# Attention and mixture of experts: late weights loaded later in the last batch, first block of the mixture prepared in attention

**Trace summary.** One profiled execution on the slowest core, in us unless ns is written; L12 is line 12 of the kernel. 1 busy time (PEld: TensorE's weight loads), 2 busy tenths in 40 slices (PEclk: granted clock), 3 DMA queues, 4 the chain that ended last, 5 costly groups with the idle time before them and its releaser, 6 DMA issues. The chain is left out here.

```text
span 2931.6 us, 43059 instructions
## 1 busy us (share of the span) xinstructions
PE 2591.9 (88%) x16032; PEld 1799.7 (61%) x16032; DVE 2269.5 (77%) x3931; ACT 1933.7 (66%) x3075; POOL 608.6 (21%) x424
## 2 busy tenths in 40 slices
PE   3788888888888967899999999999999999997997
PEld 2233333333323313688888888788788888886897
DVE  4577777667676656789889998999989988886555
ACT  1676766667676844566667666666767766665786
POOL 2012031211112111111121121211111121210476
PEclk8899989999898967899999999999999999999999
DMA  3552525254351631000000000000000000000442
GB/s 101 87 86 61 91 65 92 75 90 79 67 101 52 93 90 51 1 1 15 15 1 15 15 15 8 8 16 15 15 1 15 15 15 8 1 8 27 147 133 73
DMA packets 125634, 136.75 MB, mean 47 GB/s; under 512 B 17410, under 2 KB 105474, under 8 KB 125428
## 3 DMA queue, kind: packets, MB, share of 16 engines
q1 hardware_dynamic: 125428, 134.00, 20.1%
HBM read 87.56 MB, written 46.40 MB: 46 GB/s over the span
## 5 line engine op out<-in xcount | busy, mean ns | idle before, releaser
L491 ACT ACTIVATE probs<-psum_a 128x1024 f32<-128x1024 f32 (+3 forms) x768 | 601.1, 815 | 333.9 <-PE psum_a L807 329.6
L1487 PE MATMUL psum_f<-w,picked 128*128 128x256 f32 (+1 forms) x2304 | 712.3, 342 | 0.0
L1486 PE MATMUL psum_f<-w,picked 128*128 128x256 f32 x2304 | 617.4, 285 | 1.2 <-DVE picked L1306 1.2
L1487 PEld LDWEIGHTS psum_f<-w,picked 128*128 128x128 f32 x2304 | 444.5, 193 | 51.5
L567 DVE TENSOR_SCALAR probs<-probs 128x2048 f32<-128x2048 f32 (+3 forms) x320 | 304.0, 950 | 203.6 <-ACT probs L491 203.6
L807 PE MATMUL psum_a<-q_stack,k_stack 72*128 72x512 f16 (+3 forms) x1536 | 396.3, 349 | 56.3 <-ACT probs L491 35.0
L1486 PEld LDWEIGHTS psum_f<-w,picked 128*128 128x128 f32 x2304 | 445.1, 193 | 1.5 <-DVE picked L1306 1.5
L822 PE MATMUL psum_a<-probs,v 128*17 128x512 f32 (+3 forms) x3072 | 342.8, 520 | 10.6 <-DVE attn L579 5.9
L807 PEld LDWEIGHTS psum_a<-q_stack,k_stack 72*128 72x128 f16 x1536 | 100.6, 101 | 400.8 <-ACT probs L491 238.7
L1306 DVE TENSOR_TENSOR picked<-hid,masks 128x512 fp32r<-128x512 f32 x512 | 335.0, 714 | 10.0 <-PE psum_f L1487 6.8
L1127 ACT ACTIVATE gates<-psum_f 128x256 f32<-128x256 f32 (+1 forms) x384 | 186.4, 487 | 233.1 <-PE psum_f L1487 231.3
(11 more groups left out here) (289 smaller groups left out, 5408.2 us busy)
## 6 DMA issues: line engine op xcount, KB each, us to landing
heads_scratch<-kq_parts SPq DMA_DIRECT2D x64, 256.0 KB
k_stack<-heads_scratch SPq DMA_DIRECT2D x96, 128.0 KB
q_stack<-heads_scratch SPq DMA_DIRECT2D x96, 128.0 KB
x_in<-x_dram SPq DMA_DIRECT2D x8, 1024.0 KB, 5.5
x_res<-x_dram SPq DMA_DIRECT2D x16, 512.0 KB, 4.8
x_scratch<-y SPq DMA_DIRECT2D x16, 512.0 KB, 3.1
xs<-x_scratch SPq DMA_DIRECT2D x16, 512.0 KB, 3.9
xf_scratch<-xs SPq DMA_DIRECT2D x16, 512.0 KB, 2.9
```

Source lines behind the costliest of these rows:

```text
L491: act.activation(probs[:, s % PROB_SETS, 2 * u:2 * u + 2, q0:512], psum[:, 2 * u:2 * u + 2, q0:512], ACT.Exp, scale=exp_scale).then_inc(ex ...
L1486: pe.matmul(soft_out, x, cols[:, 1], start=start, stop=stop)
L1487: return pe.matmul(gate_out, x, cols[:, 2] if it == 0 else cols[:, 0::2], start=start, stop=stop)
```

**Starting point.**

- median of three: 2930.03 us (2920.26 to 2935.52)
- the profiled execution: 2933.28 us, span 2931.6 us
- PE (TensorE) busy: 2591.9 us, 88%
- DVE (VectorE) busy: 2269.5 us, 77%
- ACT (ScalarE) busy: 1933.7 us, 66%
- POOL (GpSimd) busy: 608.6 us, 21%
- DMA issued by the queue: 134.00 MB
- mean granted clock of TensorE: 0.936

**Task.**

```python
x = L0_attn_x                                   # (8, 1024, 256), f32
x = x + layernorm(attention(layernorm(x)))      # 16 heads, latent 64, rope, causal, clip at +-80
x = x + layernorm(mixture(layernorm(x)))
# mixture, for a block of rows xf (starts with v = 0):
probs = softmax(gelu(xf @ router_w1 + router_b1) @ router_w2 + router_b2); top 2 of 8 experts
for _ in range(2):
    ctx = concat(xf_now, v)                     # shared network and experts: gelu(ctx @ w1 + b1) @ w2 + b2
    a, b, g = split(ctrl)
    v_next = sigmoid(a) * v - softplus(b) * (x - mu);  x_next = x + 0.1 * sigmoid(g) * v_next
    halt = sigmoid(gelu(x @ halt_w1 + halt_b1) @ halt_w2 + halt_b2)   # blends old and new x and v
out = xf + integration_weight * (gelu(x @ refine_w1 + refine_b1) @ refine_w2 + refine_b2)
```

**Patch.** The late loads move from the end of window 6 into window 7, behind the store of the first output half; the ten splits move from tick 24 to tick 37 of that window. Twelve products of the raw weights with `mu` run on TensorE in ticks 36 to 41 of it, and VectorE adds them to the biases in tick 43. The last output half gets a buffer of its own, `y_last`. Rows of the mixture's first block are loaded in window 7 into the space of the values of batch 6, and get their statistics and normalisation in the last ticks of attention. The mixture loads the three other blocks (2, 3, 1) and starts with the transposes of block 0; its constant fills (`onehot`, `terms`, ones in `hid`) stand behind the first lower parts.

```diff
+    MEAN_TICK = (BATCH - 1) * STEPS + 36
+    MEAN_COLS = 6
+    job_at[MEAN_TICK + MEAN_COLS - 1] = ("MU", BATCH - 1, 0, 0)
+    SPLIT_TICK = MEAN_TICK + 1
+    X_FIRST_TICK = ALL_STEPS - 1
...
+        def y_of(b, half):
+            return late.y_last if (b, half) == (BATCH - 1, 1) else y
... (SyncE, attention)
                     load_residual(before, 0)
                     store_rows(before, 0)
                     load_residual(before, 1)
+                if w == BATCH - 1:
+                    sp.wait_ge(late_cleared, 1)
+                    for dst, src in late_loads:
+                        sp.dma_start(dst, src).then_inc(late_in, 16)
+                    sp.wait_ge(pv_done, STEPS * w)
+                    sp.dma_start(late.x_first[:], x1_dram.rearrange("(i t p) d -> i p t d", p=P, t=BT)[0]).then_inc(x_first_in, 16)
...
-                if after == BATCH - 1:
-                    sp.wait_ge(late_cleared, 1)
-                    for dst, src in late_loads:
-                        sp.dma_start(dst, src).then_inc(late_in, 16)
... (GpSimd, attention)
+                if before == BATCH - 1:
+                    pool.wait_ge(x_first_stats, 1)
+                    pool.tensor_tensor(late.row_scale[:, 1, 0], x_veps[:, 0:BT], half_neg[:, 0:BT], ALU.pow).then_inc(x_first_rstd, 1)
... (ScalarE, output rows)
-                    if (b, half) != (0, 0):
+                    if (b, half) == (BATCH - 1, 1):
+                        act.wait_ge(pv_done, STEPS * b)
+                    elif (b, half) != (0, 0):
                         act.wait_ge(x1_stored, 16 * (2 * b + half))
-                    dst = y[:, 2 * i:2 * i + 2, :]
+                    dst = y_of(b, half)[:, 2 * i:2 * i + 2, :]
... (VectorE, attention)
+                if kind == "MU":
+                    dve.wait_ge(late_in, 16 * len(late_loads))
+                    dve.wait_ge(job_done, number[job] + 1)
+                    dve.tensor_tensor(late.b1[:], late.b1[:], src[:, 0:5], ALU.add)
+                    dve.tensor_tensor(late.br1[:], late.br1[:], src[0:HIDDEN, 5:6], ALU.add).then_inc(dve_evac, 1)
+                    return
...
+                if tick == X_FIRST_TICK:
+                    first_stats()          # bn_stats of 4 tiles, moments
+                if tick == X_FIRST_TICK + 3:
+                    first_normalize()      # 4 tensor_scalar, mu - x; then_inc(late.x_first_ready, 1)
-                if w == BATCH - 1 and 24 <= t < 24 + late.SPLITS:
-                    split_late(t - 24)
+                if SPLIT_TICK <= tick < SPLIT_TICK + late.SPLITS:
+                    split_late(tick - SPLIT_TICK)
... (TensorE, attention)
+            def mean_column(m):
+                job = ("MU", BATCH - 1, 0, 0)
+                bank = psum[:, WORK_BANK + number[job] % 2, :]
+                if m == 0:
+                    pe.wait_ge(late_in, 16 * len(late_loads))
+                    bank_free(job)
+                for c in range(2):
+                    w = late.raw_w1[:, 1, c, P * m:P * m + P] if m < 5 else late.raw_wr1[:, 1, c]
+                    last = pe.matmul(bank[0:w.shape[1], m:m + 1], w, late.mu_col[:, c:c + 1], start=(c == 0), stop=(c == 1))
+                if m == MEAN_COLS - 1:
+                    last.then_inc(job_done, 1)
...
+                if MEAN_TICK <= tick < MEAN_TICK + MEAN_COLS:
+                    mean_column(tick - MEAN_TICK)
+                elif tick in job_at:
                     run(job_at[tick])
... (SyncE, mixture)
-            sp.wait_ge(late.x1_stored, 16 * XS)
-            for k in range(XS):
+            for k in (2, 3, 1):
+                if k == 1:
+                    sp.wait_ge(late.x1_stored, 16 * BLOCKS)
                 sp.dma_start(xs[:, k], blk_v[k]).then_inc(x_loaded[k], 16)
-            sp.wait_ge(late.x1_stored, 16 * BLOCKS)
... (VectorE, mixture)
-            x_row_stats(0)
-            first_values()
-            x_normalize(0)
             for c in range(2):
                 x_lower(0, 0, c)
+            first_values()                 # now with the fills, without the mean products
             x_row_stats(1)
... (TensorE, mixture)
-            for m in range(6):             # 24 products by mu_col, then_inc(mu_part, 1)
-            pe.wait_ge(weights_ready, 1)
-                    if it == 0:
-                        pe.wait_ge(xn_ready, k + 1)
+                    if it == 0 and k == 0:
+                        pe.wait_ge(late.x_first_ready, 1)
+                    if it == 0 and k > 0:
+                        pe.wait_ge(xn_ready, k)
```

More of the change, by code:

```diff
@@ L13 @@
 F8 = mybir.dt.float8e4
+I8 = mybir.dt.int8
 ALU = mybir.AluOpType
@@ L82, in __init__ @@
         self.lower_no = sb("lower_no", [P, EXPERTS, EXPERTS])
+        self.row_scale = sb("row_scale", [P, 2, TOKENS // BLOCK, BT])
+        self.rows = -(-nc.sbuf_base // 32) * 32
+        self.xs = nc.alloc_sbuf_tensor_at("xs", [P, 4, BT, D], F32, offset=self.rows)
+        self.x_first = self.xs[:, 0]
+        self.y_last = nc.alloc_sbuf_tensor_at("y_last", [P, 4, D], F32, offset=self.rows + 4 * BT * D)
+        self.x_first_ready = ctx.enter_context(nc.semaphore("x_first_ready"))
         self.x1_stored = ctx.enter_context(nc.semaphore("x1_stored"))
@@ L174, in attention @@
     ON_ACT = ("XT", "LAT", "KH", "QH", "V", "OT", "OR")
-    ON_DVE = ("XT", "LAT", "KR", "QR", "KH", "QH", "OT")
+    ON_DVE = ("XT", "LAT", "KR", "QR", "KH", "QH", "OT", "MU")
     act_value = {job: n + 1 for n, job in enumerate([job for job in jobs if job[0] in ON_ACT])}
@@ L189, in attention @@
         ident = late.ident
+        assert nc.sbuf_base <= late.rows
+        v = nc.alloc_sbuf_tensor_at("v", [P, 2, TILES, heads, dh + 1], F32, offset=late.rows)
+        sb("v_space", [P, late.rows - nc.sbuf_base + 4 * 2 * TILES * heads * (dh + 1)], I8)
         y = sb("y", [P, 4, D])
@@ L209, in attention @@
         q_stack = sb("q_stack", [BLOCKS * (dh + dr), heads, SEQ], F16)
-        v = sb("v", [P, 2, TILES, heads, dh + 1])
         probs = sb("probs", [P, PROB_SETS, 4, 512])
@@ L272, in attention @@
         late_in = sem("late_in")
+        x_first_in = sem("x_first_in")
+        x_first_stats = sem("x_first_stats")
+        x_first_rstd = sem("x_first_rstd")
         late_loads = late.loads(late_dram, consts_dram, late_raw)
@@ L338, in store_rows @@
                 sp.wait_ge(sum_ready, 2 * b + half + 1)
-                sp.dma_start(x1_v[b][:, 4 * half:4 * half + 4, :], y[:]).then_inc(x1_stored, 16)
+                sp.dma_start(x1_v[b][:, 4 * half:4 * half + 4, :], y_of(b, half)[:]).then_inc(x1_stored, 16)
             for w in range(-1, BATCH + 1):
@@ L406, in add_residual @@
                 pool.wait_ge(y_ready, n)
-                pool.tensor_tensor(y[:], y[:], x_res[:], ALU.add).then_inc(sum_ready, 1)
+                rows = y_of(b, half)
+                pool.tensor_tensor(rows[:], rows[:], x_res[:], ALU.add).then_inc(sum_ready, 1)
             def x_scale(b):
@@ L641, in y_row_stats @@
                 for t in (2 * i, 2 * i + 1):
-                    last = dve.bn_stats(y_stats[:, t, :], y[:, t, :])
+                    last = dve.bn_stats(y_stats[:, t, :], y_of(b, half)[:, t, :])
                 if i == 1:
@@ L653, in y_normalize @@
                 for t in range(4):
-                    last = dve.tensor_scalar(y[:, t, :], y[:, t, :], y_mean[:, t:t + 1], y_rstd[:, t:t + 1],
-                                             ALU.subtract, ALU.mult)
+                    rows = y_of(b, half)[:, t, :]
+                    last = dve.tensor_scalar(rows, rows, y_mean[:, t:t + 1], y_rstd[:, t:t + 1], ALU.subtract, ALU.mult)
                 last.then_inc(y_ready, 1)
@@ L692, in split_late @@
                     last = dve.tensor_tensor(raw_s2[0:64, 1], raw_s2[0:64, 1], ws2[0:64, 0].bitcast(F32), ALU.subtract)
+                if step in (7, 8):
+                    dve.wait_ge(job_done, number["MU", BATCH - 1, 0, 0] + 1)
                 if step == 7:
@@ L701, in split_late, with first_stats, first_normalize @@
                 last.then_inc(late.split, 1)
+            def first_stats():
+                dve.wait_ge(x_first_in, 16)
+                for t in range(BT):
+                    last = dve.bn_stats(x_stats[:, t, :], late.x_first[:, t, :])
+                then_wait(last)
+                spread_of(x_stats[:, 0:BT], BT, late.row_scale[:, 0, 0], x_veps[:, 0:BT]).then_inc(x_first_stats, 1)
+            def first_normalize():
+                x = late.x_first
+                dve.wait_ge(x_first_rstd, 1)
+                for t in range(BT):
+                    last = dve.tensor_scalar(x[:, t, :], x[:, t, :], late.row_scale[:, 0, 0, t:t + 1], late.row_scale[:, 1, 0, t:t + 1],
+                                             ALU.subtract, ALU.mult)
+                then_wait(last)
+                dve.tensor_tensor(x[:], late.mu[:].unsqueeze(1).to_broadcast([P, BT, D]), x[:], ALU.subtract).then_inc(late.x_first_ready, 1)
             for tick in TICKS:
```

(42 more changed lines are left out.)

**Estimate beforehand.** Two bounds were taken: a standstill in window 7 and the serial hand-over from attention to the mixture. Terms -19 + 2 - 13 + 2 - 4 + 4 = -28 gave 2902 us, range 2888 to 2920 us.

**Effect.** The kernel now needs 0.85% less time.

The changed kernel takes 2904.43 us (median of six, 2900.57 to 2910.8) against 2930.76 us for the kernel before. The ratio is 0.9915, 95% interval 0.9899 to 0.9932, which is 24.9 us off 2930.76. The profiled execution took 2906.44 us, its span is 2904.7 us.

A forecast was written before the change was run, and what follows sets the result against it.

The forecast's parts named there:

- The standstill goes: Window 7: with the late loads behind the residual rows and first store, ScalarE's wait in the exponentials goes, -19 us.
- TensorE waits some 2 us for the late loads at tick 36: Window 7, tick 36: late loads land near 1076 us, so TensorE waits 0 to 4 us for them, +2 us.
- The splits cost the same at their new place: Window 7, VectorE: the splits move unchanged onto a like mix of ticks, so their price stays, 0 us.
- The end of attention: Attention's end: second output buffer saves -4 us; first block's statistics and normalisation delay last clips and output transposes, +4 us.
- The mixture starts at once: Hand-over from attention to mixture: with block normalised and mean products done, the first transposes start at once, -13 us.
- 2 us come back behind it: Mixture's start: the constant fills now stand behind the first transposes, ahead of the first shared lower part, +2 us.

**Why the prediction was right, and which of its terms were not.**

The prediction was 2902 us (2888 to 2920), faster with a chance of 0.84. Measured were 2904.43 us, ratio 0.9915 (0.9899 to 0.9932), 24.9 us less. Its sum was -28.

**The main cause** is a standstill in window 7 that the order of one queue made. 56 late loads stood ahead of 512 KB of residual rows. GpSimd waited 31.1 us for those rows, the store of `y` came late, and ScalarE stood 19.0 us for it, with VectorE and TensorE behind it. With the late loads alone put back to their old place the kernel took 0.9971 of the time before (0.9956 to 0.9987), 8.5 us of 2934.8 less in place of 24.9, and ScalarE stood 16.8 us again. With nothing but the queue's order changed in the old kernel, the late loads still running beside the residual rows from 1005.7 us, the wait was gone and the ratio was 0.9941 (0.9918 to 0.9963), 17.3 us less. The rows then landed 18.1 us after their issue, and 19.1 us in the changed kernel with no late loads beside them: the place of the late loads, and not their traffic, was the cause. The Trainium skill says, in "DMA: Bandwidth & Descriptors", section "Issuing engines are not separate DMA queues", that all issuing engines share the same 16 DMA engines, so that issuing from several saves only the sequencer's time. Here that time was what counted: the queue spent 43.1 us on issuing the late loads, while the rows that everybody waited for had not been issued. No run here issues from a second engine.

Point by point:

- *The standstill goes, 19 us: right.* Ticks 18 to 23 went from 34.4 us to 12.4 us, 22.0 less. The rest above 19 goes along with the clock: before, TensorE ran 24.2 us of that stretch at the lower of its levels of 1.2 and 2.4 GHz, in and after the standstill, and in the changed kernel 0.4 us. But where only the queue's order was changed, 5.3 us came back between tick 24 and the last exponential (59.2 to 64.5), so that 16.7 were left.
- *TensorE waits some 2 us for the late loads at tick 36: missed, 0.* The loads were issued in 31.9 us and not in the 43 taken from the trace before, where the first three alone, right behind the stack loads, held the queue for 9.8 us (2.4 after). The last was issued at 1060.5 us, the first mean product ran at 1073.8 without such a wait.
- *The splits cost the same at their new place, 0: right in the sum, but not where the cost falls.* Tick 24 to the last exponential got 4.2 us shorter (59.2 to 55.0), but the last split now runs past the last exponential, so part of their price moved into the end of attention. With early loads, the splits at tick 24 and all else as changed, the two stretches together took 88.5 us, with mean products and splits 13 ticks later 86.2. With neither first block nor second buffer, and no standstill, they took 90.7 us with the splits at tick 24 and 88.0 with the splits at tick 37. What the first stretch gained was partly a collision that went: VectorE's two small casts took 3.19 us beside an addition of GpSimd that took 8.96, and 1.12 us with no addition beside them. (The 1108.4 us that the prediction read as the end of the splits is the start of the last one; it ends at 1110.9.)
- *The end of attention, 4 us saved by the second buffer and 4 us lost to the first block, 0 in all: missed, 7.6 us lost.* The last exponential to the mixture's first load went from 26.3 to 33.9 us. The two terms were sized well: with early loads and the splits at tick 24, the first block brought the first fill of `y` from 5.6 to 10.6 us behind the last exponential, 5.0 lost, and the buffer took the way from there to the first load from 20.7 to 17.6 us, 3.1 saved; with one buffer in the changed kernel that way took 21.9 us, with two 18.5, so 3.4. What the step had at nothing is the splits. With only the late loads and the splits moved, the first fill came 12.3 us behind the last exponential and the stretch took 33.0 us, against 26.2 where only the queue's order was changed. The last split (2.55 us) stands on VectorE ahead of the last clips; in the changed kernel the statistics and the normalised rows (1112.6 to 1115.2 us) then hold back the lower part of `attn_t`, which was due at 1111.6. TensorE was at its lower level for 22.5 us of this stretch, against 10.3 before.
- *The mixture starts at once, 13 us: right.* 12.7 less to the router's first activation (18.3 to 5.6 us) in every kernel with the prepared block.
- *2 us come back behind it: too small.* From there to the gates of unit 4 (the first four tiles of rows, of 128 each, have then passed the gates) the hand-over cost 3.3 us where it was tried with early loads (74.9 against 71.6), and 7.7 in the changed kernel (79.3). The other 4.4 went along with a lower granted clock; they are not shown to be the change's. Of the terms whose cost does not come back in another stretch, this one missed most.

The windows after and before, from the first gates of the mixture to the gates of unit 4 (us, busy us of PE, PEld, DVE, ACT and POOL with counts, then the granted clock, DMA share, GB/s):

```profile
1170.20:1222.30 52.10, 47.26 (x273) 41.65 (x274) 42.38 (x83) 31.38 (x55) 8.40 (x6) 0.81 0.00 1
```

```profile
1203.50:1250.80 47.30, 42.35 (x274) 37.41 (x275) 41.06 (x80) 31.27 (x55) 7.50 (x6) 0.91 0.00 1
```

The same 273 or 274 matmuls keep TensorE busy for 47.3 us at a granted clock of 0.81 and for 42.4 at 0.91. The stretch itself took 52.1 us after and 47.3 before. The two other kernels with the prepared block and early loads needed 47.0 us for it, so where the lower level falls there is not fixed by the hand-over itself; the changed kernel with one buffer needed 49.7, and why late loads and prepared block together are slower here stays open.

In the profiled pair the terms are: -22.0 for the standstill, -4.2 for the rest of window 7, +7.6 at attention's end, -12.7 at the hand-over, +7.7 behind it, +1.8 over the remaining 1700 us; together -21.8. The two halves of the change also stand apart in time: late loads and splits moved alone gave 15.0 us, the hand-over with the second buffer 6.8, together 21.8 against 24.9 measured for both, equal within the intervals. The mistakes of the prediction had opposite signs, 9 us too little saved in window 7 (26.2 against 17) and 15 too much saved behind it (11 forecast, 4.4 lost), and so the sum came out near. Some 7 us of both are one cost, that of the splits, which only changed its stretch. Taken up to the mixture's first load, the forecast was -17 and the measured -18.6; from there on it was -11 and the measured -3.2. That the forecast of -28 came within 3.1 us of the measured -24.9 is in part luck: in the profiled pair it is 6.2 us off.

**What to carry to other kernels.**

When all engines stand at once, follow the chain to the transfer that came late and look at when it was issued before asking how long it took to land (43 us late and 5.0 us here): a queue works in program order, and a batch of loads that nobody needs yet belongs behind the small one that a buffer's reuse hangs on. Splitting such a batch around the urgent transfers does as well as moving it. Work "prepared earlier" is only free where the engine that does it has slack; in the last ticks of a stage it delays the very hand-over that it is to shorten. Here 5.2 of the 12.7 us were given back where the prepared block was tried with early loads. Work moved later to make room, as the splits were, belongs on the same account: its price appeared at attention's end, where no term stood for it.

**What the runs showed of the hardware.**

- A standstill also costs clock, right behind it. Before, TensorE's clock fell to its lower level while all engines stood and stayed there for 23.9 us, 11 us past the restart. The granted clock was 0.56 from 1045 to 1072 us before, and 0.94 from 1040 to 1067 us after. The Trainium skill, "TensorE: Matmul & The Clock Gate", section "What's actually happening", says that the lower clock is the default state and that activity releases it; the trace agrees. Over the whole kernel it is not shown that the standstill was worth more than its 19.0 us: with nothing but the queue's order changed 17.3 us were gained, and the granted clock from tick 24 to the last exponential was 0.79 in place of 0.83.
- The granted clock of the same instructions differs between executions. Ticks 0 to 17 of window 7 are the same on TensorE, VectorE and ScalarE in all these kernels. They took 43.3 us in six profiled executions, with TensorE 13.3 to 13.4 us of it at the lower level, and 37.8 us in that of the changed kernel with one buffer, with the granted clock at 1.00 throughout.
- Issuing is not of one price: the first three late loads held the queue for 9.8 us before, 2.4 us after and 13.0 us in the kernel with the late loads around the first store. The long times are those where the last stack loads had just been issued ahead of them.
- VectorE and GpSimd slow each other. GpSimd's addition of 128x1024 took 2.4 us with VectorE idle, 5.4 to 5.7 us beside clips, and 8.96 us beside the splits, in two kernels alike; the two casts beside it took 3.19 instead of 1.12 us, and the first of them ended 0.4 us after the addition in both kernels. The Trainium skill, "SBUF — State Buffer", section "SBUF: two separate sides", says that the two share a pair of ports under an exclusive lock, held for the whole instruction. The end of that cast agrees; the rows do not show the lock itself.
